# First pair of a four-layer cross-attention kernel handled batch by batch, with reordered calls up to the second turn

**Profiler page.** One profiled execution on the slowest core, in us unless ns is written; L12 is line 12 of the kernel. 1 busy time (PEld: TensorE's weight loads), 2 busy tenths in 40 slices (PEclk: granted clock), 3 DMA queues, 4 the chain that ended last, 5 costly groups with the idle time before them and its releaser, 6 DMA issues.

```text
span 226.5 us, 5064 instructions; the slowest of 8 cores (224.0 to 226.5 us)
## 1 busy us (share of the span) xinstructions
PE 211.3 (93%) x1956; PEld 169.2 (75%) x1956; DVE 144.7 (64%) x292; ACT 153.0 (68%) x449; POOL 98.0 (43%) x97
## 2 busy tenths in 40 slices
PE   7888999999999999999999999999889999999960
PEld 3677989889897988897777878976558966556740
DVE  1185766646468762247998953449994408979873
ACT  3258999787875857514899964245995248999930
POOL 7056995958668146032557994511020200200011
PEclk9999999999999999999999999999999999999996
DMA  6684554655840000019910000000000000000000
GB/s 124 215 182 163 169 171 165 228 154 218 229 156 3 1 3 1 0 46 321 321 55 3 1 3 3 0 1 0 3 0 3 0 3 0 0 4 0 4 23 23
DMA packets 5975, 16.99 MB, mean 75 GB/s; under 512 B 832, under 2 KB 2880, under 8 KB 5312
## 3 DMA queue, kind: packets, MB, share of 16 engines
q1 hardware_dynamic: 5952, 16.68, 23.6%
HBM read 16.41 MB, written 0.26 MB: 74 GB/s over the span
## 4 chain that ended last, share of the span: by engine, by line
PE 63%; ACT 14%; DVE 9%; DMA 7%; POOL 3%; issue 2%; SPq 0%; POOLq 0%; DVEq 0%
ACT probs L1665 9%; DMA w_raw<-w_dram 7%; PE ps_w L442 7%; PE ps_w L730 7%; PE ps_t L529 6%; PE ps_t L540 6%; PE ps_w L485 5%; PE ps_w L739 5%; PE ps_s L507 4%; ACT pt L1673 4%; PE ps_w L562 3%; PE ps_t L625 3%; DVE probs L1200 3%; PE ps_s L812 2%; DVE negmax L1208 2%
## 5 line engine op out<-in xcount | busy, mean ns | idle before, releaser
L1665 ACT ACTIVATE probs<-probs,negmax 128x128 f32<-128x128 f32 (+1 forms) x128 | 46.3, 425 | 9.8 <-DVE negmax L1208 9.7
L1868 POOL TENSOR_TENSOR probs<-probs,rsum 128x1024 f32<-128x1024 f32 (+1 forms) x16 | 29.6, 1865 | 19.8 <-DVE rsum L1061 19.5
L1606 ACT ACTIVATE probs<-ps_s,negmax 128x256 f32<-128x256 f32 x64 | 29.8, 494 | 0.5 <-DVE negmax L1056 0.5
L1208 DVE TENSOR_REDUCE negmax<-probs 128x4 f32<-128x512 f32 (+1 forms) x40 | 26.6, 677 | 0.6 <-DVE q_m L1258 0.2
L625 PE MATMUL ps_t<-ident,probs 128*128 128x128 f32 x160 | 23.5, 280 | 2.0 <-ACT probs L1665 1.7
L1673 ACT COPY pt<-ps_t 128x512 f32<-128x512 f32 x40 | 22.2, 581 | 3.7 <-PE ps_t L625 3.7
L625 PEld LDWEIGHTS ps_t<-ident,probs 128*128 128x128 f32 x160 | 17.4, 140 | 9.1 <-ACT probs L1665 5.0
L1883 POOL TENSOR_SCALAR var_eps<-mv 128x1 f32<-128x1 f32 (+1 forms) x10 | 2.8, 279 | 44.1 <-DVE mv L1159 42.3
L1056 DVE TENSOR_REDUCE negmax<-ps_s 128x4 f32<-128x1024 f32 x15 | 17.8, 1216 | 4.2 <-PE ps_s L507 4.2
L1875 POOL TENSOR_TENSOR probs<-probs,rsum 128x512 f32<-128x512 f32 x16 | 16.4, 1040 | 9.1 <-DVE rsum L1236 9.1
L1704 ACT ACTIVATE gelu_t<-ps_w,col 128x128 f32<-128x128 f32 x32 | 9.2, 371 | 16.5 <-PE ps_w L730 16.4
(11 more groups left out here) (160 smaller groups left out, 526.7 us busy)
## 6 DMA issues: line engine op xcount, KB each, us to landing
m_w<-wm_dram SPq DMA_DIRECT2D x2, 2048.0 KB, 13.5
w_raw<-w_dram SPq DMA_DIRECT2D x7, 512.0 KB, 7.5
wv_raw<-w_dram SPq DMA_DIRECT2D x8, 256.0 KB, 4.3
a_w<-wa_dram SPq DMA_DIRECT2D x2, 1024.0 KB, 7.8
row<-rows_dram SPq DMA_DIRECT2D x1, 1376.0 KB, 8.1
a_w<-wa_dram SPq DMA_DIRECT2D x1, 704.0 KB, 9.2
w_raw<-w_dram SPq DMA_DIRECT2D x2, 256.0 KB, 4.9
wo<-wo_t_dram SPq DMA_DIRECT2D x1, 512.0 KB, 5.8
```

The costliest lines, as they stand in the source:

```text
L1208: nc.vector.tensor_reduce(negmax[:, n % 4, half * heads:(half + 1) * heads], split_heads(layer, probs[:, n % 4, half * 512:(half + 1) * 51 ...
L1606: ins = nc.scalar.activation(probs[:, slot, j * LEN:(j + 1) * LEN], ps_s[:, n % 2, h, it * LEN:(it + 1) * LEN], ACT.Exp, bias=negmax[:, sl ...
L1665: ins = nc.scalar.activation(part, part, ACT.Exp, bias=negmax[:, n % 4, j:j + 1], scale=1.0, accum_out=psum_row[:, n % 4, j:j + 1] if laye ...
L1868: nc.gpsimd.tensor_tensor(pv, pv, rsum[:, n % 4, first:4].unsqueeze(2).broadcast_to(list(pv.shape)), ALU.mult).then_inc(probs_ready, 1)
```

**Old kernel.**

- time, median of 3 runs: 228.7 us (228.1 to 228.8)
- time of the profiled execution: 228.35 us
- span of its slowest core: 226.5 us (the 8 cores: 224.0 to 226.5)
- granted TensorE clock, by core: 0.990 to 0.996
- PE busy: 211.3 us, 93% of the span
- ACT busy: 153.0 us, 68%
- DVE busy: 144.7 us, 64%
- POOL busy: 98.0 us, 43%
- chain that ended last: PE 63%, ACT 14%, DVE 9%, DMA 7%, POOL 3%, issue 2%

**Reference program.**

```python
for i in range(2):                                   # two chunks of 128 positions, own weights each
    h = einsum('od,bdl->bol', Wq_list[i], z1ss[:, :, s:e])
    h = h + einsum('od,bdl->bol', Wi_list[i], u1ss[:, :, s:e])
q, k, v = split(concatenate(chunks, axis=2), 3, axis=1)
rq = q + r_w_bias[None, :, :, None]
prob = softmax(einsum('bndi,bndj->bnij', rq, k) * SCALE, axis=-1)
attn_vec = einsum('bnij,bndj->bndi', prob, v)
x = einsum('od,bdl->bol', Wo, attn_vec) + bo[None, :, None] + z1ss   # then a layer norm over d
```

**Patch.** The first pair's products are done for each batch by itself, batch 0 in the `ps_w` banks and batch 1 in the `ps_t` banks, and rounded and split by batch. The context is loaded by batches instead of by position chunks, the first batch ahead of the second half of the first weights. The small column table is loaded from ScalarE's queue. The second value weights are issued ahead of the wait for the second pair's weights. The first unit's own path for maximum, reciprocal and normalization is gone, and the first scores start with their hi terms. The calls of every engine up to the second turn stand in a new order. The diff leaves out the list of bank uses, where only line breaks differ.

```diff
@@ -233,7 +235,7 @@
         amask = sb("amask", [P, B, TOK])
 
 
-        z_loaded = [sem(f"z_loaded{k}") for k in range(1 + CH)]
+        z_loaded = [sem(f"z_loaded{k}") for k in range(1 + B)]
         col_loaded = sem("col_loaded")
         ident_loaded = sem("ident_loaded")
         row_loaded = sem("row_loaded")
@@ -272,11 +274,6 @@
         scores_ready = sem("scores_ready")
         max_ready = sem("max_ready")
 
-        first_scores = sem("first_scores")
-        first_max = sem("first_max")
-        first_exp = sem("first_exp")
-        first_recip = sem("first_recip")
-        first_normalized = sem("first_normalized")
         exp_done = sem("exp_done")
         recip_ready = sem("recip_ready")
         probs_ready = sem("probs_ready")
@@ -317,7 +314,13 @@
         final_scaled = per_batch("final_scaled")
         final_ready = per_batch("final_ready")
 
-        first_key = sem("first_key")
+        first_q_hi = sem("first_q_hi")
+        first_k_hi = sem("first_k_hi")
+        second_ready = sem("second_ready")
+        second_copied = sem("second_copied")
+
+        def first_bank(i, b):
+            return (ps_w, ps_t)[b][:, i, 0:LEN]
 
         block = ctx.enter_context(nc.Block())
 
@@ -353,22 +356,23 @@
                 at = slice(k * PART, (k + 1) * PART)
                 sp.dma_start(w_raw[:, 0, at], w0[0, :, at]).then_inc(w_first_loaded[k], 16)
 
+            def load_ctx(b):
+                sp.dma_start(z_raw[:, 1, b, :], ctx_in[b]).then_inc(z_loaded[1 + b], 16)
+
             sp.dma_start(z_raw[:, 0], x.rearrange("b d l -> d b l")).then_inc(z_loaded[0], 16)
             load_first(0)
+            load_ctx(0)
             load_first(1)
-            for c in range(CH):
-                at = slice(c * P, (c + 1) * P)
-                sp.dma_start(z_raw[:, 1, :, at], ctx_in.rearrange("b d l -> d b l")[:, :, at]).then_inc(z_loaded[1 + c], 16)
-            sp.dma_start(col[:], cols).then_inc(col_loaded, 16)
+            load_ctx(1)
 
             sp.wait_ge(w_first_loaded[0], 16)
             load_w(1)
             sp.wait_ge(w_first_loaded[1], 16)
             sp.dma_start(ident[:], ident_in).then_inc(ident_loaded, 16)
             load_wv(0)
+            load_wv(1)
 
             sp.wait_ge(w_loaded[1], 16)
-            load_wv(1)
             load_w(2)
             load_wv(2)
             load_wv(3)
@@ -378,8 +382,11 @@
                      6: [(a1_w, wa1, wa1_loaded)], 7: [(a2_w, wa2, wa2_loaded)]}
             for m in range(RAW, PAIRS):
 
-                bank, before = USES[f"k0_{m - RAW}"]
-                sp.wait_ge(w_ready[bank], before + 1)
+                if m == RAW:
+                    sp.wait_ge(second_ready, 2)
+                else:
+                    bank, before = USES[f"k0_{m - RAW}"]
+                    sp.wait_ge(w_ready[bank], before + 1)
                 load_w(m)
 
                 sp.wait_ge(w_loaded[m % RAW], 16 * (m // RAW + (m % RAW > 0)))
@@ -448,7 +455,7 @@
                 dst = begin(f"{what}0_{m}").rearrange("p (b l) -> p b l", b=B)
                 if m == 1:
                     pe.wait_ge(second_split, 1)
-                    pe.wait_ge(z_split, 1 + CH)
+                    pe.wait_ge(z_split, 1 + B)
                 else:
                     pe.wait_ge(w_split, m - 1)
                 for c in range(CH):
@@ -456,19 +463,28 @@
                         mm = terms0(dst, what, m, c, s)
                 end(f"{what}0_{m}", mm)
 
+            def first_product(s, i, b):
+
+                for c in range(CH):
+                    at = slice(c * P, (c + 1) * P)
+                    mm = pe.matmul(first_bank(i, b)[:, at], w_raw[:, 0, (s * 2 + i) * CH + c, :], z_raw[:, s, b, at],
+                                   start=s == 0 and c == 0, stop=s == SRC - 1, skip_group_check=True)
+                return mm
+
             def first_pieces():
 
-                dst = {what: begin(f"{what}0_0").rearrange("p (b l) -> p b l", b=B) for what in "qk"}
-                for s in range(SRC):
-                    pe.wait_ge(w_first_loaded[s], 16)
-                    for i, what in enumerate("qk"):
-                        for c in range(CH):
-                            pe.wait_ge(z_loaded[s * (1 + c)], 16)
-                            at = slice(c * P, (c + 1) * P)
-                            mm = pe.matmul(dst[what][:, :, at], w_raw[:, 0, (s * 2 + i) * CH + c, :], z_raw[:, s, :, at],
-                                           start=s == 0 and c == 0, stop=s == SRC - 1, skip_group_check=True)
-                        if s == SRC - 1:
-                            end(f"{what}0_0", mm)
+                pe.wait_ge(w_first_loaded[0], 16)
+                pe.wait_ge(z_loaded[0], 16)
+                for i in range(2):
+                    for b in range(B):
+                        first_product(0, i, b)
+                pe.wait_ge(w_first_loaded[1], 16)
+                pe.wait_ge(z_loaded[1], 16)
+                for i, what in enumerate("qk"):
+                    end(f"{what}0_0", first_product(1, i, 0))
+                pe.wait_ge(z_loaded[2], 16)
+                for i in range(2):
+                    first_product(1, i, 1).then_inc(second_ready, 1)
 
             def piece0_v(j, b):
 
@@ -490,34 +506,35 @@
 
                 m, b = UNITS0[n]
                 k, slot = m % 2, n % 2
-                copied(f"q0_{m}")
-                if n == 0:
-                    pe.wait_ge(first_key, 1)
+                if m:
+                    copied(f"q0_{m}")
+                    copied(f"k0_{m}")
                 else:
-                    copied(f"k0_{m}")
+                    pe.wait_ge(first_q_hi, b + 1)
+                    pe.wait_ge(first_k_hi, b + 1)
                 if n >= 2:
 
                     pe.wait_ge(exp_done, n - 1)
                 terms = ((q0_hi, k0_hi), (q0_lo, k0_hi), (q0_hi, k0_lo))
                 tiles = [(it, t, h) for it in range(CH) for t in range(3) for h in range(2)]
-                if n == 0:
-                    tiles = [(it, t, h) for h in range(2) for it in range(CH) for t in range(3)]
+                if m == 0:
+                    tiles = [(it, t, h) for t in range(3) for it in range(CH) for h in range(2)]
                 for i, (it, t, h) in enumerate(tiles):
+                    if m == 0 and t and (it, h) == (0, 0):
+                        if b == 0:
+                            copied(f"{'-qk'[t]}0_0")
+                        else:
+                            pe.wait_ge(second_copied, t)
                     q, kk = terms[t]
                     mm = pe.matmul(ps_s[:, slot, h, it * LEN:(it + 1) * LEN],
                                    q[HALF[h], k, b, it * P:(it + 1) * P], kk[HALF[h], k, b, :],
-                                   start=t == 0, stop=t == 2)
-                    if n == 0 and i == 5:
-                        mm.then_inc(first_scores, 1)
+                                   start=t == 0 and (m > 0 or it == 0), stop=t == 2, skip_group_check=m == 0)
                 mm.then_inc(scores_ready, 1)
 
             def turn0(n):
 
                 pe.wait_ge(probs_ready, n + 1)
-                if n == 0:
-
-                    pe.wait_ge(first_normalized, 1)
-                elif n >= 2:
+                if n >= 2:
 
                     pe.wait_ge(o_copied, n - n % 2)
                 for jt in range(CH):
@@ -571,16 +588,16 @@
             stay_awake(LEN)
             first_pieces()
             stay_awake(B * LEN)
-            for n in range(B):
-                scores0(n)
+            scores0(0)
+            scores0(1)
             piece0("q", 1)
             piece0("k", 1)
-            for b in range(B):
-                piece0_v(0, b)
-            piece0("q", 2)
+            piece0_v(0, 0)
+            piece0_v(0, 1)
             scores0(2)
             scores0(3)
             pe.wait_ge(ident_loaded, 16)
+            piece0("q", 2)
             turn0(0)
             piece0("k", 2)
             turn0(1)
@@ -1032,13 +1049,13 @@
             def copy_q0(m):
 
                 src = ready(f"q0_{m}")
-                dve.wait_ge(q0_hi_ready, m + 1)
+                dve.wait_ge(q0_hi_ready, m)
                 copied(f"q0_{m}", low(flat(q0_lo, m), src, ALU.add, col_of("r_w_bias", m), flat(q0_hi, m)))
 
             def copy_k0(m):
 
                 src = ready(f"k0_{m}")
-                dve.wait_ge(k0_hi_ready, m + 1)
+                dve.wait_ge(k0_hi_ready, m)
                 copied(f"k0_{m}", low(flat(k0_lo, m), src, ALU.mult, SCALE0, flat(k0_hi, m)))
 
             def copy_v0(j, b):
@@ -1060,71 +1077,60 @@
                 dve.wait_ge(exp_done, n + 1)
                 nc.vector.reciprocal(rsum[:, n % 4, 0:heads], psum_row[:, n % 4, 0:heads]).then_inc(recip_ready, 1)
 
-            def first_row_max(h):
-
-                dve.wait_ge((first_scores, scores_ready)[h], 1)
-                nc.vector.tensor_reduce(negmax[:, 0, h * 2:h * 2 + 2], ps_s[:, 0, h, :].rearrange("p (i l) -> p i l", i=CH),
```

(112 more changed lines are left out.)

**Predicted.** TensorE was taken as gapless from 20.11 us for the first layer, so only time ahead counts: 0.4 from the transfer, up to 0.3 from the value-product gap; 228.7 minus about 0.6 is 228.1 us, range 227.1 to 229.1.

**Effect.** The edit hardly moved the run time (+0.5%).

The changed kernel takes 229.27 us (median of 17 runs) against 228.32 us for the kernel before in the same sessions (17 runs): a ratio of 1.005, 95% interval 1.0032 to 1.0069. It is slower by about half a per cent. The forecast was 228.1 us, range 227.1 to 229.1. In some executions one half of the chip, or both, runs at a lower clock; those are left out of every ratio here, and the first three kernels under Experiments ran on a chip that did so nearly always, with mean core clocks down to 0.94, so their times are not compared.

A forecast was written before the change was run, and what follows sets the result against it.

The forecast's parts named there:

- the end of the first pair's scores near 13.3 us: First pair, rounded and scored by batches: scores end near 13.3 us instead of about 14.4.
- the end of the second weights' split near 15.3: VectorE, with the 1.21 us row maximum ahead of the split: split ends near 15.3 us, before at 13.83.
- the second pair's start about 0.8 us later: TensorE's second pair projection starts about 0.8 us later than its 14.46.
- TensorE's work at an unchanged rate: Second pair on TensorE: two projections and the query's remainder end near 18.2 us, first value product near 19.7.
- slack takes the delay up: Chain ahead of the second value product: existing slack absorbs the second pair's start about 0.8 us later.
- an earlier transfer of the third pair's weights: Issued about 0.4 us earlier, may land near 17.3; release of second value product moves from 20.11 to about 19.7.
- The other side: Context batch delays first weights; maximum ahead of split starts second pair 1.5 us late, half unabsorbed: 229.5 us; slower chance 0.22.
- Its other half: First context batch, queued ahead of the second half of the first weights, delays these; part of the 229.5 us case.

The follow-up runs named there:

- the first three kernels under Experiments: Changed kernel with the split ahead of the first maximum; changed kernel with two dummy matmuls; kernel before with the maxima ahead of the split; times not compared.

**Why the prediction was wrong.**

The forecast was 228.1 us, a gain of 0.6; measured were 229.27 us, against 228.32 before. The main cause of the slowdown is the new order of calls. It puts the first unit's row maximum ahead of the second pair's weight split on VectorE, and the first unit's exponentials ahead of the next value rounding and the second pair's query rounding on ScalarE. TensorE then stands still for 1.9 to 2.4 us ahead of the second pair, and on some cores its clock falls after that. Done alone, with all else as before, the new order made the kernel slower by 0.57% (ratio 1.0057, interval 1.0027 to 1.0087). With the old order put back and the batchwise products and loads kept, the kernel took 0.9985 of the time before (0.9967 to 1.0003).

Point by point:

- The forecast put the end of the first pair's scores near 13.3 us, the end of the second weights' split near 15.3, and the second pair's start about 0.8 us later. On the slowest core of each profile this came out: 13.25, 15.04, and 15.14 for 14.46. But these are two different cores; over all eight the median start went from 13.5 to 14.8 us.
- It took TensorE's work at an unchanged rate: two projections and the query's remainder were to end near 18.2. This step failed, and it set the slowest core. After the gap of 1.9 to 2.4 us the granted clock fell on three of the eight cores, to 0.57 over 16 to 20 us; on the slowest core the second pair took 4.35 us where the work at full clock is about 2.9 (two projections of 1.43 to 1.44 each, as the chain of waits shows them later), and the value projections started at 19.3. A core that started its second pair at the same time and kept its clock started them at 18.4. The Trainium skill, "TensorE: Matmul & The Clock Gate", section "Part 1: The HAM clock gate", has the clock at one of two levels by how busy TensorE has lately been, watched in windows that do not start with the kernel. The traces agree on the two levels (a matmul every 0.12 us or every 0.21 us here) and fit the rest: cores 2 and 6 had gaps of 2.3 us and kept 1.00, core 5 had 1.9 and lost it, so the length of the gap alone did not decide.
- It said that slack takes the delay up. This failed on most cores. The slack was read from one core of the kernel before, its slowest, where the third pair's weights landed at 17.69 us and held the second value projection until 20.11. Five of the eight cores had no such wait: core 4 started its second pair at 12.96 and its value projections at 16.23, and after the change these stand at 14.71 and 18.01. All eight cores are now about where only the badly served ones had been, with the median start of the value projections at 18.3 instead of 16.8, and the time is that of the slowest of eight. For the slowest core itself the slack was there: the five cores that kept their clock have spans of 225.8 to 226.4 us, below the 226.5 of the slowest before.
- How the loss divides between these two is estimated, not settled. With two dummy matmuls in the gap no core's clock fell before 22 us, in two profiles of eight cores each, and the time was still 1.0033 of before (1.0012 to 1.0054), so the delay costs by itself. On the chip that ran both, the slowest of cores 0 to 3 had a median span of 225.9 us before, 226.2 with the dummies, and 227.2 with the new order alone, where the clock falls; of cores 4 to 7 it was 226.6, 227.2 and 228.2. That gives 0.3 to 0.6 us for the delay and about 1.0 for the clock.
- It took an earlier transfer of the third pair's weights as the gain, 0.4 us. This was not what the path waited for: on the slowest core of the changed kernel the chain from 8.7 to 45 us is TensorE and its gap, and no core waits at the second value projection any more, because all come to it later. Nor was the transfer issued sooner: at a median of 10.5 us over the cores, before and after.
- The other side was named, the maximum ahead of the split, at 229.5 us with the second pair 1.5 us late. The delay came (1.3 us on the median core, 1.75 on core 4), and the size is near the 229.27 measured, but by a sum without a fall of the clock, so the closeness is in part luck. Its other half, a context load that delays the first weights, did not come: the first scores ended at a median of 12.8 us instead of 13.6. What was not seen is ScalarE. With only the split put back ahead of the maximum, the second pair started at 12.99 us on core 4 and yet the value projections at 18.01, because the query rounding stood behind four exponentials (1.93 us) and a value rounding. The Trainium skill, "TensorE: Matmul & The Clock Gate", section "Architectural detail: the array is 16× 32×32, not 1× 128×128", calls the queues of ScalarE and VectorE strictly first in, first out; that trace agrees, with a wait of 1.9 us on all eight cores.
- The batches themselves bring little in time. The first scores end 0.8 us sooner on the median core, but with the old order put back TensorE then waits for the second weights' split (0.76 us on core 4), and the value projections start at a median of 16.7 us for 16.8.

**What to carry to other kernels.**

Where the time is that of the slowest of several cores, read slack on all of them: a wait for a transfer that hides a delay on one core is absent on the next, and a delay common to all cores then sets the time. When a call is moved forward on an engine that works in order, follow every call behind it up to TensorE's next need; a fix on one engine alone may only move the gap, as it did here from ahead of the second pair to ahead of the value projections. A gap on TensorE is to be priced twice, by its length and by the clock that may fall after it: here a gap of 1.9 us made the next 2.9 us of work take 4.35 on one core and left it as it was on the next.

**What the runs showed of the hardware.**

A standstill of 1.9 us between dense stretches was followed by a lowered clock on some cores of the changed kernel, and one of 2.3 us was not on others; with the new order alone 1.6 us was enough on one core. In the changed kernel the lowered clock came 1.2 to 1.5 us after work had begun again (core 5: second pair from 15.14, with a matmul every 0.12 us up to about 16.4 and every 0.21 after it). With the new order alone it was there at once (core 7: every 0.21 us from the first matmuls, at 14.70). It was back to full before 20 us in both.

Separately, three kernels on one chip showed 0.95 to 0.97 on cores 4 to 7 over 140 to 160 us, and the stretch from the first product of probabilities and values to the end lasted 0.6 to 0.9 us longer there than the 196.9 of the undisturbed cores. Read by 2 us, with the old order put back, core 4 stands at 0.81 from 146 to 150 us and at 1.00 before 144 and after 152: a short stretch at a level between the two that the gap in front shows.
